# Down projection of the first 1024 tokens as seven block products per pair of column groups, in a fused attention and FP4 feed-forward layer

**Profile.** One profiled execution on the slowest core, in us unless ns is written; L12 is line 12 of the kernel. 1 busy time (PEld: TensorE's weight loads), 2 busy tenths in 40 slices (PEclk: granted clock), 3 DMA queues, 4 the chain that ended last, 5 costly groups with the idle time before them and its releaser, 6 DMA issues.

```text
span 3885.0 us, 82831 instructions; the slowest of 8 cores (3880.1 to 3885.0 us)
## 1 busy us (share of the span) xinstructions
PE 3801.6 (98%) x31325; PEld 2464.6 (63%) x31745; DVE 2296.7 (59%) x4109; ACT 1438.8 (37%) x1739; POOL 216.6 (6%) x409
## 2 busy tenths in 40 slices
PE   7999999999999999999999999999999999999998
PEld 5888888887888888888654444444444444444443
DVE  3466667675776767666157666666123686664036
ACT  0255555556555555666932211111000111121001
POOL 1100000000000000000000000000000000000010
PEclk9999999999999999999999999999999999999999
DMA  8868677687776857778556422222457242223474
GB/s 135 132 120 158 135 140 144 127 157 137 155 141 135 156 124 148 149 142 161 119 149 190 157 87 87 87 87 103 153 178 259 98 152 87 87 99 121 153 244 165
DMA packets 349400, 540.26 MB, mean 139 GB/s; under 512 B 184528, under 2 KB 263376, under 8 KB 327888
## 3 DMA queue, kind: packets, MB, share of 16 engines
q1 hardware_dynamic: 301056, 329.84, 28.0%
q0 software_dynamic: 44352, 183.52, 27.4%
q10 hardware_dynamic: 3600, 21.50, 1.3%
HBM read 572.52 MB, written 115.34 MB: 177 GB/s over the span
## 4 chain that ended last, share of the span: by engine, by line
PE 94%; DMA 2%; DVE 2%; issue 1%; ACT 1%; POOL 0%; DVEq 0%; ACTq 0%; POOLq 0%; SPq 0%
PE pJ L510 14%; PE pS L654 14%; PE pC L603 11%; PE pS L584 10%; PE pJ L520 10%; PE pC L654 8%; PE pS L726 8%; PE pJ L654 6%; PE pJ L626 6%; PE pC L726 3%; PE pJ L726 3%; DMA x<-xc 1%; DMA wraw_scr<-bits 1%; PE pJ L747 0%; PE pC L747 0%
## 5 line engine op out<-in xcount | busy, mean ns | idle before, releaser
L830 ACT ACTIVATE P<-pS 128x1024 bf16<-128x1024 f32 x1024 | 1036.5, 1026 | 488.0 <-PE pS L584 480.6
L603 PE MATMUL pC<-V,P 128*128 128x129 bf16 x8192 | 634.1, 220 | 9.3 <-DVE ctxg L1107 8.9
L603 PEld LDWEIGHTS pC<-V,P 128*128 128x128 bf16 x8192 | 534.1, 98 | 43.1 <-issue 13.3
L584 PE MATMUL pS<-Q,K 128*128 128x512 bf16 x1710 | 536.2, 379 | 19.4 <-ACT P L830 1.3
L510 PE MATMUL pJ<-x,wq 128*128 128x256 bf16 x2256 | 328.1, 274 | 7.5 <-DMA x<-xc 4.3
L726 PE MATMUL pS<-wd,hffnT 128*128 128x512 bf16 x1382 | 303.5, 379 | 1.4
L510 PEld LDWEIGHTS pJ<-x,wq 128*128 128x128 bf16 x2256 | 213.3, 98 | 82.9 <-issue 9.9
L1286 DVE BATCH_NORM_STATS2 statY<-y 128x6 f32<-128x512 f32 x60 | 40.6, 691 | 347.1 <-ACT y L897 347.1
L726 PEld LDWEIGHTS pS<-wd,hffnT 128*128 128x128 bf16 x1408 | 137.7, 98 | 166.2
L1554 POOL DMA_DIRECT2D x<-xc x260 | 138.5, 534 | 1655.1 <-PE pJ L520 1597.5
L890 ACT ACTIVATE slo<-tu 128x512 bf16<-128x512 f32 x88 | 55.4, 630 | 471.8 <-DVE tu L1268 471.8
(11 more groups left out here) (185 smaller groups left out, 5361.0 us busy)
## 6 DMA issues: line engine op xcount, KB each, us to landing
x<-xc POOLq DMA_DIRECT2D x264, 512.0 KB, 7.1
wraw<-wraw_scr SPq DMA_DIRECT2D x88, 1024.0 KB, 4.8
wd<-wdn_scr SPq DMA_DIRECT2D x173, 512.0 KB, 3.7
wraw_scr<-bits SPq DMA_DIRECT2D x88, 512.0 KB, 4.7
wdn_scr<-bits SPq DMA_DIRECT2D x44, 512.0 KB, 5.0
T<-xrows SPq DMA_DIRECT2D x16, 1024.0 KB, 10.2
h_scr<-T ACTq DMA_DIRECT2D x16, 1024.0 KB, 8.2
res<-h_scr POOLq DMA_DIRECT2D x16, 1024.0 KB, 9.1
```

Source lines behind the costliest of these rows:

```text
L584: mm = t.matmul(M.pS[n % 2][:, h * 512:(h + 1) * 512], M.K[s % 2][:, l, kt * 128:(kt + 1) * 128], M.Q[s % 2][:, l, qc * 512:(qc + 1) * 512 ...
L603: mm = t.matmul(M.pC[:, o:o + 129], M.P[n % 3][:, h * 512 + qt * 128:h * 512 + (qt + 1) * 128], M.V[s % 2][:, 2 * p + h, l, :], start=(p = ...
L830: a.activation(out=M.P[n % 3][:], in_=M.pS[n % 2][:], func=AF.Exp, bias=0.0, scale=NORM).then_inc(S.exp_done, 1)
```

**Old kernel.**

| | us |
|---|---|
| median of 3 runs | 3887.77 |
| the profiled execution | 3886.53 |
| its span on the slowest core | 3885.0 |
| PE busy | 3801.6 (98%) |
| DVE busy | 2296.7 (59%) |
| ACT busy | 1438.8 (37%) |
| PE share of the chain that ended last | 94% |

**Task.**

```python
# per batch: sq 4096, h 2048, 16 heads of 128, I 5632
mixed = x @ Wqkv.T                       # q, k, v
ctx = softmax(q k^T / sqrt(128)) v
x = layernorm(x + ctx @ Wproj.T + bproj)
w_gu   = fp4_values(gate_up_packed) * gate_up_scales   # [2 * 5632, 2048]
w_down = fp4_values(down_packed) * down_scales         # [2048, 5632]
gate, up = split(x @ w_gu.T)
h = silu(gate) * up
y = h @ w_down.T                         # what the change acts on
x = layernorm(x + y / sqrt(mean(y * y) + 1e-6))
```

**Patch.** For the first chunk of 1024 tokens, the two token halves (rows a = 0, 1 of the left matrix), the two pairs of 128-row blocks in each weight tile (the inner index k) and two column groups `grp` and `grp + 2` form 2 x 2 block products. Each pair of column groups is computed by seven products with sums of blocks in place of eight: 14 products of 11 x 8 = 88 matmuls. Two of the products add onto a bank that another product left (`m2` onto `m1`, `m7` onto `m6`). The weights' sums are formed on VectorE right after each second down unit is dequantised (22 times) and stored to `wds_scr`; the activations' sums are formed after the last gate/up step. VectorE, not ScalarE, now reads the banks; finished 128x512 blocks go through three staging tiles to `y_scr` in memory, and are read back for the last norm, which for all eight token tiles of this chunk now runs within the gate/up steps of the second chunk. The dequantisation's table of steps is built anew with the sums in it. The second chunk's down projection stays as it was.

```diff
+FAST_RING = 7
+FAST_PARTS = (DN_UT + 1) // 2
+FAST_LOADS = 14 * FAST_PARTS
+STAGES = 3
+REST = 3
...
+    for u in range(DEQ_UNITS):
+        yield from ((u, ns) for ns in (560, 560, 560, 560, 1220, 1220))
+        if is_sum_unit(u):
+            yield from ((u, ns) for ns in (690, 690, 690, 690))
...
+FAST_ORDER = ("m1", "m6", "m2", "m7", "m5", "m3", "m4")
+FAST_READS = ("m1", "m6", "m7", "m5")
+FAST_BLOCKS = {"m2": (0, 0), "m5": (1, 1), "m4": (1, 0), "m3": (0, 1)}
...
 
+        self.fast_w = [at(o, f"fast_w{j}", [128, 2, 2, 512], BF16) for j, o in enumerate(
+            (t0 + 16384, r5, r5 + 4096, t0, t0 + 4096, t0 + 8192, t0 + 12288))]
+        self.s2 = at(r3 + 12288, "s2", [128, DN_UT, 2, 512], BF16)
+        self.s1 = at(r3 + 34816, "s1", [128, DN_UT, 2, 512], BF16)
+        self.s4 = [at(o, f"s4{j}", [128, k, 2, 512], BF16)
+                   for j, (o, k) in enumerate(((t0 + 20480, 6), (w0, 5)))]
+        self.c_t = [at(r3 + 2048 * j, f"c_t{j}", [128, 512], F32) for j in range(4)]
+        self.c_a = [at(o, f"c_a{j}", [128, 512], F32)
+                    for j, o in enumerate((r3 + 8192, r3 + 10240, w0 + 10240, w0 + 12288))]
+        self.stage = [at(o, f"stage{j}", [128, 512], F32)
+                      for j, o in enumerate((w0 + 14336, r5 + 8192, r5 + 12000))]
...
+        if name == "m3":
+            return lambda ut: self.s4[ut // 6][:, ut % 6]
+        h = {"m1": self.h_half(0, 0), "m2": self.h_half(0, 1), "m4": self.h_half(1, 1),
+             "m7": self.h_half(1, 0), "m5": self.s1, "m6": self.s2}[name]
+        return lambda ut: h[:, ut]
...
+def pe_fast_read(t, S, idx, tt):
+    grp, name = idx // 7, FAST_ORDER[idx % 7]
+    if name in FAST_READS:
+        t.wait_ge(S.fast_read, fast_reads(grp, name, tt))
+    else:
+        t.wait_ge(S.c_made, blocks_made(grp, name, tt))
+def pe_down_fast(t, S, M, idx):
+    grp, k = divmod(idx, 7)
+    name = FAST_ORDER[k]
+    h = M.fast_h(name)
+    if idx == 0:
+        t.wait_ge(S.h_hi, GU_OPS - 1)
+        t.wait_ge(S.h_lo, GU_OPS - 1)
+    if grp == 0 and name == "m6":
+        t.wait_ge(S.h_lo, GU_OPS)
+        t.wait_ge(S.h_hi, GU_OPS)
+    if grp == 0 and name in ("m6", "m7", "m3"):
+        t.wait_ge(S.a_sum, {"m6": 2, "m7": 3, "m3": 5}[name])
+    for part in range(FAST_PARTS):
+        n = idx * FAST_PARTS + part
+        _, slot, first, tiles = fast_load(n)
+        t.wait_ge(S.wd_in[slot], 16 * (n // FAST_RING + 1))
+        for ut in range(first, first + tiles):
+            if idx == 0:
+                t.wait_ge(S.h_lo, 4 * ut + 2)
+            for tt in range(4):
+                if ut == 0 and idx >= 2:
+                    pe_fast_read(t, S, idx - 2, tt)
+                for j in range(2):
+                    last = ut == DN_UT - 1 and j == 1
+                    mm = t.matmul(M.bank(4 * (idx % 2) + tt), h(ut)[:, j, tt * 128:(tt + 1) * 128],
+                                  M.fast_w[slot][:, ut - first, j, :],
+                                  start=(name not in ("m2", "m7") and ut == 0 and j == 0), stop=last,
+                                  skip_group_check=True)
+                if last:
+                    mm.then_inc(S.fast_done, 1)
+        if part < FAST_PARTS - 1:
+            mm.then_inc(S.fast_used, 1)
 def pe_down(t, S, M, hf, oc):
     ch, a = divmod(hf, 2)
     for ut in range(DN_UT):
-        du = (hf * 4 + oc) * DN_UT + ut
-        t.wait_ge(S.wd_in[du % WD_RING], 16 * (du // WD_RING + 1))
+        du = ((hf - 2) * 4 + oc) * DN_UT + ut
+        t.wait_ge(S.wd_in[du % WD_RING], 16 * (fast_loads_in(du % WD_RING) + du // WD_RING + 1))
         if a == 0 and oc == 0:
             if ut == 0:
...
-        for hf in (2 * ch, 2 * ch + 1):
+        if ch == 0:
+            for idx in range(14):
+                pe_down_fast(t, S, M, idx)
+            continue
...
     b, c = M.bank(4 * r + 1), M.bank(4 * r + 2)
     a.wait_ge(S.product_done, products(g, "m5"))
+    if g == GU_OPS:
+        a.wait_ge(S.y_stat, 2)
+        for j in range(32 - STAGES, 32):
+            a.wait_ge(S.block_stored[j % STAGES], blocks_stored(j))
     if g == 0:
...
+def act_block_store(a, S, M, c):
+    r, oc = fast_block(c)
+    a.wait_ge(S.c_made, c + 1)
+    a.dma_start(out=M.d_y[r * 128:(r + 1) * 128, oc * 512:(oc + 1) * 512],
+                in_=M.stage[c % STAGES][:]).then_inc(S.block_stored[c % STAGES], 16)
 
...
     if u >= 2:
         v.wait_ge(S.wt_stored[u % 2], weights_stored(u - 2))
+    if is_sum_unit(u - 1):
...
+def dve_down_sums(v, S, M, u):
+    b11, b21 = (M.weights(u - 1)[:, 1024 * k:1024 * k + 1024] for k in range(2))
+    b12, b22 = (M.weights(u)[:, 1024 * k:1024 * k + 1024] for k in range(2))
+    t2, t3 = (M.sgn[:].bitcast(BF16)[:, 1024 * k:1024 * k + 1024] for k in range(2))
+    first = 4 * ((u - 2 * GU_OPS) // 2)
+    v.wait_ge(S.deq_done, u + 1)
+    v.wait_ge(S.wt_stored[(u - 1) % 2], weights_stored(u - 1))
+    v.tensor_tensor(out=b11, in0=b12, in1=b11, op=ALU.subtract).then_inc(S.deq_sum, 1)
+    yield
+    v.wait_ge(S.deq_sum, first + 1)
+    v.tensor_tensor(out=t2, in0=b22, in1=b11, op=ALU.subtract).then_inc(S.deq_sum, 1)
+    yield
+    v.wait_ge(S.deq_sum, first + 2)
+    v.tensor_tensor(out=b21, in0=b21, in1=t2, op=ALU.subtract).then_inc(S.deq_sum, 1)
+    yield
+    v.tensor_tensor(out=t3, in0=b22, in1=b12, op=ALU.subtract).then_inc(S.deq_sum, 1)
+    yield
 
 
 def dve_all_units(v, S, M, exact):
...
+def dve_h_sums(v, S, M):
+    a11, a12, a21, a22 = (M.h_half(a, k) for a in range(2) for k in range(2))
+    v.wait_ge(S.product_done, products(GU_OPS - 1, "m6"))
+    v.wait_ge(S.h_lo, GU_OPS)
+    v.wait_ge(S.h_hi, GU_OPS)
+    v.tensor_tensor(out=M.s1[:], in0=a21, in1=a22, op=ALU.add).then_inc(S.a_sum, 1)
+    v.wait_ge(S.a_sum, 1)
+    v.tensor_tensor(out=M.s2[:], in0=M.s1[:], in1=a11, op=ALU.subtract).then_inc(S.a_sum, 1)
+    v.tensor_tensor(out=a21, in0=a11, in1=a21, op=ALU.subtract).then_inc(S.a_sum, 1)
+    v.wait_ge(S.a_sum, 2)
+    for j, ut in enumerate((slice(0, 6), slice(6, DN_UT))):
+        v.tensor_tensor(out=M.s4[j][:], in0=a12[:, ut], in1=M.s2[:, ut],
+                        op=ALU.subtract).then_inc(S.a_sum, 1)
+def dve_fast(v, S, M, idx):
+    grp, k = divmod(idx, 7)
+    name = FAST_ORDER[k]
+    for tt in range(4):
+        bank = M.bank(4 * (idx % 2) + tt)
+        pt, pa, pb = M.c_t[tt][:], M.later(grp, tt, 0), M.later(grp, tt, 1)
+        v.wait_ge(S.fast_done, 4 * idx + tt + 1)
+        if name == "m1":
+            v.tensor_copy(out=pt, in_=bank).then_inc(S.fast_read, 1)
+        if name == "m6":
+            v.wait_ge(S.fast_read, fast_reads(grp, "m1", tt))
+            v.tensor_tensor(out=pa, in0=bank, in1=pt, op=ALU.add).then_inc(S.fast_read, 1)
+        if name == "m7":
+            v.tensor_tensor(out=pb, in0=bank, in1=pt, op=ALU.add).then_inc(S.fast_read, 1)
+        if name not in FAST_BLOCKS:
+            continue
+        c = blocks_made(grp, name, tt) - 1
+        stage = M.stage[c % STAGES][:]
+        if c >= STAGES:
+            v.wait_ge(S.block_stored[c % STAGES], blocks_stored(c - STAGES))
+        if name == "m2":
+            v.tensor_copy(out=stage, in_=bank).then_inc(S.c_made, 1)
+        else:
+            v.wait_ge(S.fast_read, fast_reads(grp, "m5" if name == "m3" else "m7", tt))
+            v.tensor_tensor(out=stage, in0=bank, in1=pa if name == "m3" else pb,
+                            op=ALU.add).then_inc(S.c_made, 1)
+        if name == "m5":
+            v.tensor_tensor(out=pa, in0=bank, in1=pa, op=ALU.add).then_inc(S.fast_read, 1)
+        r, oc = fast_block(c)
+        v.wait_ge(S.c_made, c + 1)
...
+        if ch == 0:
+            dve_h_sums(v, S, M)
+            for idx in range(14):
+                dve_fast(v, S, M, idx)
+                if idx == 11:
+                    for _ in dve_x_sums(v, S, M, 1, exact):
+                        pass
+                if idx == 12:
+                    dve_w_sums(v, S, M, GU_OPS)
+            finish = itertools.chain(dve_finish(v, S, M, 0), dve_finish(v, S, M, 1))
+            continue
+        for hf in (2, 3):
...
     pool_res_load(g, S, M, 0)
...
     y.dma_start(out=out, in_=src).then_inc(S.wt_stored[u % 2], 16)
+    if is_sum_unit(u):
+        ut, grp = divmod(w - GU_OPS, 2)
+        y.wait_ge(S.deq_sum, 4 * ((u - 2 * GU_OPS) // 2) + 4)
+        for t0, buf in ((0, M.bits[0]), (2, M.sgn)):
+            y.dma_start(out=M.d_wds[grp, t0:t0 + 2, ut].rearrange("t p k n -> p t (k n)"),
+                        in_=buf[:].bitcast(BF16).rearrange("p (t n) -> p t n", t=2)
+                        ).then_inc(S.sum_stored, 16)
...
+def sp_fast_load(y, S, M, n):
+    if n >= FAST_RING:
+        idx, part = divmod(n - FAST_RING, FAST_PARTS)
+        if part < FAST_PARTS - 1:
+            y.wait_ge(S.fast_used, (FAST_PARTS - 1) * idx + part + 1)
+        else:
+            y.wait_ge(S.fast_done, 4 * idx + 4)
+    idx, slot, first, tiles = fast_load(n)
+    y.dma_start(out=M.fast_w[slot][:, 0:tiles],
```

(201 more changed lines are left out.)

69 lines of the change are left out of this document (34 added, 35 removed).

**Outcome.** New time over old: 1.0132, so slower.

The changed kernel is slower: its ratio to the kernel before is 1.0132, with a 95% interval of 1.0089 to 1.0176. It took 3936.0 and 3941.8 us against 3887.1 and 3887.8 us.

What follows compares the result with a forecast made beforehand. The prediction took TensorE to bound the kernel where the change acts; 3888 us less 38 for the shorter down projection plus 6 (3 for the turn to the second chunk, 3 in attention) gave 3856 us, range 3845 to 3876.

Steps and rivals of the forecast that it cites:

- 0.95 for a change within 2%: Whole kernel: chance 0.95 of a time within 2%, against 0.02 for faster and 0.03 for slower by over 2%.
- The shorter down projection: First chunk's down projection: 1232 matmuls in place of 1408, 176 fewer at 216 ns, all on the path, saving 38 us.
- The loads and the activations' sums keep ahead of TensorE: First chunk's down projection: loads keep up; five activation sums of 6.3 us end near 34 us, third product starts at 38.
- The turn to the second chunk: End of first down projection: stores take 8 us after the last matmul, 5 us of matmuls run before, costing 3 us.
- Attention pays 3 us for the sums: Attention: 22 x 4 sums add 59 us to VectorE, 69% busy and holding TensorE 8.9 us at the context; charged 3 us.
- The way to the other side: Attention: each of 22 sums and its 5.0 us store wait reaches TensorE in full, 169 us, so 4019 us; no separate chance.

**Why the prediction was wrong.**

The main cause of the slower time is VectorE's wait for the stores of the weights' sums. It stood 104.8 us in front of the buffers that held them, in the attention phase, and the reads that TensorE needs stood behind it; with the same work and a longer gap before the buffers are used again, the kernel took 3868.9 us in place of 3936.0. The prediction was 3856 us, 32 us faster than before, with a range of 3845 to 3876; the kernel became about 50 us slower. Its 0.95 for a change within 2% came true on the other side of zero, which bears out none of its steps.

- **The shorter down projection, 176 matmuls fewer at 216 ns, 38 us.** Right: the stage went from 303.9 to 265.9 us, with TensorE busy throughout.
- **The loads and the activations' sums keep ahead of TensorE.** Right: in the 266.1 us of the stage TensorE was busy for 266.1 us. One count was off, without harm: the activations need four sums of 11264 elements, the last made in two pieces, and not five. They took 6.0 us each and ended 26 us into the stage, where 34 were reckoned.
- **The turn to the second chunk, 3 us.** At the end of the stage the fourth block waits for a staging tile, and ScalarE holds the next gate/up step until the last store has landed. The mechanism was right, its size short. The 3.7 us reckoned for each store was the row of a weight load. The last block but three was stored in 3.6 us, the last in 5.6 us, and ScalarE's copy for the next gate/up step began about 10 us after the last matmul where 8 were reckoned, so TensorE waited 5.5 us. The chain of the kernel after (start, length, what):

```profile
3072.21 0.45 PE pC L889 x2
3072.89 0.70 DVE stage L1616
3073.66 3.60 DMA y_scr<-stage
3077.42 0.70 DVE stage L1616
3078.19 5.61 DMA y_scr<-stage
3083.93 0.59 ACT tu L1065
```

- **Attention pays 3 us for the sums.** This is the step that failed: attention paid 56 us for the sums and their stores in the median of the cores, 63 us on core 0. The step weighed 59 us of added VectorE work against an engine that is 69% busy, and asked how long TensorE was held at the context (8.9 us, which did not move). The work is indeed nearly free: with the sums kept and only their stores and the waits for these left out, the kernel took 3866.9 us. But each sum sits in a buffer that the next dequantisation unit overwrites. The table of steps, which spreads VectorE's dequantisation over attention, left 4 or 5 steps of about 1.8 us before that, and the second store of a pair took 9.2 us in the median, the slowest 13.4 us. On core 3 VectorE stood 104.8 us in 19 such waits, and TensorE about 49 us behind it, plus some 22 us of lower clock. With stores and waits kept and the sums cut to two columns the kernel took 3925.3 us, and attention ended within 2 us of where the full change ended it, so the wait alone makes the loss. With all the work kept and the rest after each pair raised from 3 to 6 steps, each step of the table being given 15 ns more work, it took 3868.9 us, so the loss can be avoided without giving up any of the work.
- **The way to the other side: each of 22 sums (2.7 us) and its wait for a store (5.0 us) reaches TensorE in full, 169 us.** The second half of that mechanism is the one that acted, and the first did not: the waits came to 104.8 us on VectorE, close to 22 x 5.0, and under half of that, 49 us, reached TensorE. The prediction gave no reason why the store's landing would be hidden; the steps between the last sum and the next use follow from the diff and were not counted. The 5.0 us, the row of another store, was also too short for stores issued in pairs.
- **The table of steps, not in the sum.** Built anew it costs about 6 us even without any sums (with sums, stores and waits left out and the table kept, attention ended at 1965.4 us against 1959.7 us on core 0), with one wait of 8.8 us on a V read. Which move of the table brings that wait was not tried.

The Trainium skill, "DMA: Bandwidth & Descriptors", section "Rules for kernel authors", says to issue a transfer early, compute, and wait on its semaphore late. The kernels with 3 and 6 steps of rest agree with that: 3936 against 3869 us for the same transfers.

**What to carry to other kernels.**

When a change stores a result from a buffer that the same engine will write again, count the time from its last write to the next use, by the schedule, and set it against the slowest landing of such a store in that phase (here 13.4 us, where the row of another store of the same size said 5.0); the engine's busy share says nothing about it. On VectorE, whose instructions ran in the order of its program here, a wait placed in background work holds the urgent reads behind it as well, so put it where the transfer has surely landed. Short gaps on TensorE cost more than the gaps: here 49 us of waits came with some 22 us of lower clock.

**What the runs showed of the hardware.**

- 57 us of added VectorE work in 750 us of attention, on an engine that was busy for 426 us of them without it, cost TensorE about 1 us of waits when no store had to be awaited.
- Two stores of 512 KB issued half a microsecond apart took 7.5 and 9.2 us in the median from issue to landing, and up to 13.4 us, amid attention's traffic with the DMA engines 73% busy. Stores of the same size in the same phase that were not issued as a pair took 4.5 us in the median.
- After TensorE had waited 2.1 us, and after 5.5 us, the granted clock stood at 0.50 for some 3 and 4 us of the matmuls that followed.
- Twenty-two such pairs of stores, 23 MB, did not slow attention measurably once nobody waited long for them: it ended at 1965.2 us with them, with the longer rest, and at 1965.1 us without, in the median of the eight cores.
